# Two small transfers a step moved from SyncE's to ScalarE's queue, a part of the second norm moved behind c's copy on VectorE, and one more wait on GpSimd

## The chip, the cores and the metric

One core of one Trainium2 chip. The metric is the device time of one execution in microseconds. Before the change three runs took 949.96, 950.5 and 952.23 us, median 950.5.

## The reference

x is (16, 512, 256): 16 batches of 512 nodes with 256 features, adj is (512, 512) and sparse. All is float32. Two layers, each with a layer norm over its sum with its input:

```
x = LN(x + norm_adj @ (x @ W) + bias)            norm_adj = D^-1/2 adj D^-1/2
q, k, v = split(x @ w_qkv), 8 heads of 32
p = softmax(q k^T * scale, masked where adj == 0)
o = (p v) @ w_proj + b_proj
x = LN(x + o + (LN(o) * ln_gamma + ln_beta))
```

## The kernel before, in words

Each engine runs a program of its own, with waits on semaphores between them. The matrix products in fp32 are split in a high and a low part, and three products are summed (`split_sum`); so most results leave PSUM by a ScalarE copy (`..._hi`) and a VectorE remainder (`..._lo`).

**Steps and slots.** `run` goes over i = -2 to 17, and each step has 16 slots. Step i scores batch i, and beside it carries pieces of its neighbours by hand-written slot numbers: the graph layer of batch i+2 (`first`), norm, queries and keys of batch i+1 (`front`), the weighted sum for batch i-1 (`last`), and the projection with the second and third norm of batch i-2 (`back`).

**The softmax in two passes.** The 32 score tiles of a batch (128 x 512, two a slot) are multiplied (line 452), masked and reduced to a row maximum by VectorE (line 781), and ScalarE takes exponentials only for the row sums (line 597, two a slot). With maximum and log of the sum each row has a constant c. The scores are then computed again, transposed, with c and a row of ones as two more rows of the contraction: `score_t`, a mask matmul (line 472) and the product (line 476). ScalarE's exponential of this (`exp_t`, line 589, two a slot) is the finished weight. Three PSUM banks go round for it, so a `score_t` needs the exponentials of some tiles before. The first `score_t` of slot 12 needs the second exponential of slot 11; the second of slot 13 needs the first of slot 12.

**c, in two halves g of 16 columns.** `c_column` (VectorE, lines 757, 760, 762: a subtraction, a rounded copy, the remainder of it) stands in slot 9 for g = 0 and in slot 1 of the next step for g = 1. TensorE transposes it at the end of the same slot (`transpose_c`, line 460) in the bank turn of a score tile. VectorE copies it to SBUF in slot 10 or 2 (`c_row_copy`, line 771), ahead of its score tiles. Two DMAs of 8 KB (`load_c`, line 269) put it in two rows of the query stack. The first `score_t` of slot 12 or 4 needs them. TensorE's second score of slot 10 waits for c's copy, since it takes that bank (`wait_turn`, line 437).

**Queues.** SyncE's queue (SP in the profile) issues all DMAs in the order of its `step`. Ahead of `load_c(i, 0)` stand six transfers of 256 KB for the next batch's stacks (`load_stack`, line 284), 1.5 MB, and behind it `load_x(i+3, 0)` (line 261), 256 KB.

**VectorE around the change.** `ln2_add(back, h)` computes two tiles of the second norm: two instructions of line 843 and two of line 848, both with operands in SBUF. h = 0 stands in slot 8 and h = 1 in slot 9, behind the slot's score tiles. `ln3_stats` in slot 11 needs both, then ScalarE's `inverse_root(back, 2)` in slot 12 needs the statistics, ahead of that slot's `exp_t`. `z_lo_part` (line 728) stands in slot 10.

**GpSimd** does three additions a batch in two halves each: `add_bias` (943), `add_o` (960) and `add_beta` (970). `add_beta(i, 0)` and `(i, 1)` are in slots 10 and 12 of its own program and wait for `y` and for the `ln2_add` of batch i-2, whose buffer they reuse.

**ScalarE in slot 10 and 2**: `exp_row`, in slot 10 z's copy, in slot 2 v's copy, `exp_row`, then `exp_t`.

Of the kernel before, what the change touches and what calls it, by code (L numbers as in the profile page):

```python
# [5 lines left out]
def gcn_attention_resnorm_kernel(nc: bass.Bass, x, adj, w_gcn, b_gcn, w_qkv, w_proj, b_proj, ln_gamma, ln_beta, out):  # L6
# [24 lines left out]
    P = 128  # L31
# [3 lines left out]
    G = C  # L35
# [21 lines left out]
    def minus(b, k):  # L57
        return b - k if isinstance(b, int) else (b[0], b[1] - k)

    def live(b):  # L60
        return not isinstance(b, int) or 0 <= b < B

    def parity(b):
        return (b if isinstance(b, int) else b[1]) % 2
# [4 lines left out]
    def upto(per, b, k):  # L69

        return per * b + k if isinstance(b, int) else b[0] * (2 * per) + (per * b[1] + k)
# [14 lines left out]
    with ExitStack() as ctx:  # L86
# [131 lines left out]
        def unit_of_slot(i, s):  # L218

            return (i, s - 12) if s >= 12 else (minus(i, 1), s + 4)  # L220
# [16 lines left out]
        @block.sync  # L237
        def _(sp):
            for h in range(2):
                tiles = slice(2 * h, 2 * h + 2)  # L240
                sp.dma_start(adj_raw[:, tiles, :], adj.rearrange("(t p) m -> p t m", p=P)[:, tiles, :]).then_inc(adj_loaded[h], 16)
            sp.dma_start(x_raw[:, :, :], x_v[0][:, 0:2, :]).then_inc(x_loaded, 16)
            sp.dma_start(o[:, 2:4, :], x_v[0][:, 2:4, :]).then_inc(x_late, 16)
            sp.dma_start(wg_raw, w_gcn.rearrange("(c p) d -> p c d", p=P)).then_inc(g_loaded, 16)
            sp.dma_start(bias_g[:, :], b_gcn.partition_broadcast(P)).then_inc(g_loaded, 16)
            sp.dma_start(wp_raw, w_proj.rearrange("(c p) d -> p c d", p=P)).then_inc(w_loaded, 16)
            sp.dma_start(wq_raw, w_qkv.rearrange("(c p) d -> p c d", p=P)).then_inc(w_loaded, 16)
            for tile, row in ((bias_p, b_proj), (gamma, ln_gamma), (beta, ln_beta)):
                sp.dma_start(tile[:, :], row.partition_broadcast(P)).then_inc(w_loaded, 16)
            sp.wait_ge(ones_made, 1)  # L250
            for n in range(4):
                row = k_stack[n // 2][KS + n % 2:KS + n % 2 + 1, :, :].rearrange("o h n -> o (h n)")
                sp.dma_start(row.rearrange("o (a b) -> o a b", b=N // 8).bitcast(f32), ones[:, :]).then_inc(ones_loaded, 16)

            def load_x(b, h):

                if live(b):
                    free, biased = ahead(sp, upto(T, b, 2 * h)), ahead(sp, upto(2, b, h))
                    wait(sp, x_split, free)
                    wait(sp, xb_set, biased)  # L260
                    sp.dma_start(x_raw[:, :, :], x_v[index(b)][:, 2 * h:2 * h + 2, :]).then_inc(x_loaded, 16)

            def load_c(b, g):

                if live(b):
                    sp.wait_ge(c_rows_set, upto(G, b, g + 1))
                    for n in range(2):
                        row = q_stack[parity(b)][KS + n:KS + n + 1, g * J:(g + 1) * J, :]
                        sp.dma_start(row.rearrange("o j (t p) -> o (j t) p", p=P).bitcast(f32),
                                     c_rows[n * QUAD:(n + 1) * QUAD, :].bitcast(f32)).then_inc(c_loaded[g], 16)  # L270

            def load_stack(b, g, which):


                if live(b):
                    split = ahead(sp, upto(2 * G, b, 2 * g + which + 1))
                    free = ahead(sp, upto(2 * UNITS, minus(b, 2), (g + 1) * 2 * UNITS // G))
                    sp.wait_ge(qk_lo_set, split)
                    wait(sp, st_made, free)
                    stack = (q_stack, k_stack)[which][parity(b)]  # L280
                    done = (q_loaded, k_loaded)[which][parity(b)][g]
                    parts = ((stage_hi, stage_lo, stage_hi), (stage_hi, stage_hi, stage_lo))[which]
                    for n, part in enumerate(parts):
                        sp.dma_start(stack[n * HD:(n + 1) * HD, g * J:(g + 1) * J, :].bitcast(f32),
                                     part[:, which, :].bitcast(f32)).then_inc(done, 16)

            def store(b):
                if live(b):
                    given = ahead(sp, upto(T, b, T))
                    sp.wait_ge(res_set, given)  # L290
                    sp.dma_start(out_v[index(b)], o[:, :, :]).then_inc(stored, 16)

            def step(i):
                if i != 0:
                    load_stack(i, 1, 1)
                if i == 0:
                    load_stack(0, 1, 0)
                load_c(minus(i, 1), 1)
                if not first_step(i):
                    load_x(minus(i, -2), 1)  # L300
                if i == 0:
                    load_stack(0, 1, 1)
                load_stack(minus(i, -1), 0, 0)
                load_stack(minus(i, -1), 0, 1)
                load_c(i, 0)
                load_x(minus(i, -3), 0)
                if not filling(i):
                    load_stack(minus(i, -1), 1, 0)
                store(minus(i, 2))

            run(sp, step)
            sp.wait_ge(stored, 16 * B)

# [218 lines left out]
        def _(act):  # L532
# [49 lines left out]
            def exp_t(b, u):  # L582

                if live(b):
                    for n in range(2):
                        act.wait_ge(st_made, upto(2 * UNITS, b, 2 * u + n + 1))
                        if n == 0:
                            wait(act, av_made, upto(G * T, b, (u - PT_RING) // 2 + 1))
                        nc.scalar.activation(pt[:, (b * UNITS + u) % PT_RING, n, :], ps[:, st_bank(u, n)[0], :],  # L589
                                             ACT.Exp).then_inc(p_exp, 1)  # L590
# [15 lines left out]
            def inverse_root(b, n):  # L606

                if live(b):
# [5 lines left out]
                    act.wait_ge(root_sem, upto(per, b, at + 1))  # L614
                    nc.scalar.activation(root[n][:, :], root[n][:, :], ACT.Exp, scale=-0.5).then_inc(root_sem, 1)

            def step(i):
                first, front, last, back = minus(i, -2), minus(i, -1), minus(i, 1), minus(i, 2)
                for s in range(SLOTS):
                    exp_row(i if s else last, (2 * s - 2) % TILES)  # L620

                    if s == 0 and i != 0:
                        qk_hi(i, 1, 1)
                    if s in (1, 2):
                        v_copy(i, s - 1)
                    if s in (3, 4) and i == 0:
                        qk_hi(0, 1, s - 3)
                    if s == 5:
                        yt_hi_part(front, 0)
                        yt_hi_part(front, 1)  # L630
                    if s in (7, 8):
                        qk_hi(front, 0, s - 7)
                    if s == 13 and not filling(i):
                        qk_hi(front, 1, 0)
                    if s in (6, 14):
                        ot_round(last, (s - 6) // 8)
                    exp_row(i if s else last, (2 * s - 1) % TILES)
                    if s in (10, 12):
                        z_hi_part(first, (s - 10) // 2)
                    if s == 1:  # L640
                        inverse_root(front, 0)
                    if s == 7:
                        inverse_root(back, 1)
                    if s == 12:
                        inverse_root(back, 2)
                    exp_t(*unit_of_slot(i, s))
                    if s == 0:
                        ln_sum(last, 1)
                    if s == 8:
                        ln_sum(i, 0)  # L650
# [5 lines left out]
        def _(dve):  # L656
# [207 lines left out]
            def step(i):  # L864
                first, front, last, back = minus(i, -2), minus(i, -1), minus(i, 1), minus(i, 2)
                for s in range(SLOTS):
# [34 lines left out]
                        ln2_stats(back, s // 6)  # L901
                    if s == 7:
                        ln2_rstd(back)
                    if s in (8, 9):
                        ln2_add(back, s - 8)
                    if s == 11:
                        ln3_stats(back)
                    if s == 13:
# [16 lines left out]
        def _(pool):  # L925
# [37 lines left out]
            def add_beta(b, h):  # L963

                if live(b):
                    if h == 0:
                        pool.wait_ge(y_set, upto(T, b, T))
                    wait(pool, ln2_step, upto(LN2_STEPS, minus(b, 2), 16 + 4 * h))
                    tiles = slice(2 * h, 2 * h + 2)
                    nc.gpsimd.tensor_tensor(yb[:, parity(b), tiles, :], y[:, parity(b), tiles, :],  # L970
                                            beta[:, :].unsqueeze(1).to_broadcast([P, 2, D]), ALU.add).then_inc(yb_set, 1)
# [36 lines left out]
```

## Time and profile before

| | |
|---|---|
| median of three runs | 950.5 us |
| profiled execution, its own time | 953.49 us |
| its span | 951.7 us |
| mean granted TensorE clock | 0.969 |
| TensorE, VectorE, ScalarE, GpSimd busy | 92, 82, 79, 14% |
| DMA | 71.59 MB, mean 75 GB/s |
| line 762, VectorE | 32 times, 174 to 1141 ns |
| c's DMAs | 64 of 8 KB, 2.7 us to landing (median) |

A span begins with the first and ends with the last instruction; the time of a run is a little longer. A row of the timeline gives start, duration, engine, line, instruction, output and inputs, the count of instructions merged, and in brackets the idle time before it with what ended it, as inferred from semaphores. "issue" there means that no releaser was found, which can hide a DMA or another engine. PE is TensorE's matmul, PEld its weight loads, which show best when TensorE goes on, since a matmul's end is modelled. SPq is SyncE's DMA queue.

### The profile page before, as it was taken

The page shows a single profiled execution, that of the slowest core. Times are in us where ns is not written, and L with a number is a line of the kernel's source. Part 1 is how long each engine was busy: PE and PEld are TensorE (multiplying, and loading weights), DVE is VectorE, ACT ScalarE, POOL GpSimd, SP SyncE. Part 2 cuts the span into 40 slices and gives each one's busy share as a digit, 9 for nine tenths or more (in the row PEclk, how much of TensorE's full clock was granted, in tenths as well). Part 3 has the DMA queues.
Part 4 walks back from the last instruction along what each step waited for, and adds up shares of the span by engine and source line. Part 5 has one row for each costly group of instructions (what it writes and reads, how often), then busy time and mean ns, then how long its engine had stood idle before and what let it go on. Part 6 is the DMA issues. An engine that isn't in the chain of part 4 may idle for free. (4 is left out here: it accounts for less than half of the span.)

```text
span 951.7 us, 15590 instructions
## 1 busy us (share of the span) xinstructions
PE 871.3 (92%) x4684; PEld 561.0 (59%) x4684; DVE 776.5 (82%) x2384; ACT 756.5 (79%) x1875; POOL 132.5 (14%) x114
## 2 busy tenths in 40 slices
PE   5777999999999999999999999999999999979782
PEld 4654656656575666656575666657565666636341
DVE  6666676888889898888989898888989888786945
ACT  4145798888889888888889898888888888889961
POOL 4101010111112021111102011111102011111111
PEclk9977899999999999999999999999999999999997
DMA  5359435273655636274655627265554626264001
GB/s 157 52 70 124 68 59 81 45 99 67 79 90 83 97 51 102 41 105 75 79 90 76 102 44 104 45 95 85 79 90 68 103 44 99 36 83 75 8 17 44
DMA packets 49188, 71.59 MB, mean 75 GB/s; under 512 B 5329, under 2 KB 23761, under 8 KB 49105
## 3 DMA queue, kind: packets, MB, share of 16 engines
q1 hardware_dynamic: 49104, 70.60, 48.3%
q8 instruction: 38, 0.62, 0.3%
q14 instruction: 46, 0.37, 0.2%
HBM read 11.27 MB, written 8.39 MB: 21 GB/s over the span
## 5 line engine op out<-in xcount | busy, mean ns | idle before, releaser
L597 ACT ACTIVATE neg_s<-neg_s,neg_max 128x512 f32<-128x512 f32 x512 | 369.7, 724 | 83.9 <-DVE neg_max L781 82.1
L781 DVE CUSTOM_DVE_ANT_0 neg_s<-ps,negmask 128x512 f32<-128x512 f32 x512 | 332.7, 685 | 60.0 <-issue 33.1
L589 ACT ACTIVATE pt<-ps 128x512 f32<-128x512 f32 x512 | 275.2, 593 | 19.7 <-PE ps L476 19.7
L476 PE MATMUL ps<-q_stack,k_stack 98*128 98x512 f32 x512 | 269.1, 583 | 9.1 <-DMA q_stack<-c_rows 9.0
L472 PE MATMUL ps<-negmask_t,ident_b 128*128 128x512 bf16 x512 | 200.1, 391 | 10.3 <-ACT pt L589 10.3
L452 PE MATMUL ps<-k_stack,q_stack 96*128 96x512 f32 x512 | 178.2, 419 | 22.8 <-DVE c_rows L771 10.8
L452 PEld LDWEIGHTS ps<-k_stack,q_stack 96*128 96x128 f32 x512 | 99.0, 194 | 63.4 <-DVE neg_max L781 18.5
L472 PEld LDWEIGHTS ps<-negmask_t,ident_b 128*128 128x128 bf16 x512 | 49.5, 97 | 126.9 <-issue 71.8
L489 PE MATMUL ps<-pt,v 128*32 128x512 f32 x1024 | 123.8, 601 | 0.0
L476 PEld LDWEIGHTS ps<-q_stack,k_stack 98*128 98x128 f32 x512 | 102.9, 201 | 13.1 <-issue 12.6
L597 ACT ACTIVATION_READ_ACCUMULATOR neg_s<-neg_s,neg_max 128x1 f32 x512 | 101.1, 197 | 0.0
L960 POOL TENSOR_TENSOR yb<-yb,o 128x512 f32<-128x512 f32 x32 | 41.1, 1285 | 309.2 <-DVE o L724 309.2
L943 POOL TENSOR_TENSOR xb<-x_raw,bias_g 128x512 f32<-128x512 f32 x31 | 40.0, 1290 | 274.8 <-DVE y L714 198.8
L970 POOL TENSOR_TENSOR yb<-y,beta 128x512 f32<-128x512 f32 x32 | 41.4, 1295 | 210.4 <-DVE o L848 210.4
L743 DVE SCALAR_TENSOR_TENSOR stage_lo<-ps,stage_hi 128x512 fp32r<-128x512 f32 x64 | 44.2, 690 | 24.6 <-ACT stage_hi L568 24.6
L489 PEld LDWEIGHTS ps<-pt,v 128*32 128x32 f32 x1024 | 26.7, 109 | 61.5 <-issue 58.5
L353 PE MATMUL ps<-at_hi,x_hi 128*128 128x512 f32 x128 | 52.7, 412 | 4.3 <-DVE at_lo L666 2.2
L321 PE MATMUL ps<-yt_hi,wq_hi 128*128 128x512 f32 x128 | 52.9, 413 | 1.7 <-DVE yt_lo L728 1.7
L321 PE MATMUL ps<-yt_lo,wq_hi 128*128 128x512 f32 x128 | 52.6, 411 | 0.0
L321 PE MATMUL ps<-yt_hi,wq_lo 128*128 128x512 f32 x128 | 52.6, 411 | 0.0
L353 PE MATMUL ps<-at_hi,x_lo 128*128 128x512 f32 x128 | 51.2, 400 | 0.0
L353 PE MATMUL ps<-at_lo,x_hi 128*128 128x512 f32 x128 | 51.0, 398 | 0.0
(96 smaller groups left out, 1418.6 us busy)
## 6 DMA issues: line engine op xcount, KB each, us to landing
q_stack<-stage_hi SPq DMA_DIRECT2D x64, 256.0 KB, 5.4
k_stack<-stage_hi SPq DMA_DIRECT2D x64, 256.0 KB, 7.7
q_stack<-stage_lo SPq DMA_DIRECT2D x32, 256.0 KB, 5.6
k_stack<-stage_lo SPq DMA_DIRECT2D x32, 256.0 KB, 9.9
out<-o SPq DMA_DIRECT2D x16, 512.0 KB, 6.0
x_raw<-in_x SPq DMA_DIRECT2D x31, 256.0 KB, 3.7
pt<-in_adj SPq DMA_DIRECT2D x2, 512.0 KB, 4.4
q_stack<-c_rows SPq DMA_DIRECT2D x64, 8.0 KB, 2.7
```

The source lines that it names most:

```text
L321: last = nc.tensor.matmul(dst, a, b, start=n == 0, stop=n == len(terms) - 1)
L353: last = nc.tensor.matmul(ps[:, misc_bank(c), :], p, q, start=half == 0 and n == 0, stop=half == 1 and n == len(terms) - 1)
L452: nc.tensor.matmul(ps[:, SA + turn % 2, :], q_stack[parity(b)][0:KS, g * J + j, t * P:(t + 1) * P], k_stack[parity(b)][0:KS, g * J + j, :] ...
L472: nc.tensor.matmul(ps[:, bank, :], ident_b[:, :], negmask_t[:, m, :], start=True, stop=False)
L476: nc.tensor.matmul(ps[:, bank, :], k_stack[parity(b)][0:KC, h, m * P:(m + 1) * P], q_stack[parity(b)][0:KC, h, :], start=False, stop=True) ...
L489: last = nc.tensor.matmul(ps[j * HD:(j + 1) * HD, AV, :], v[:, parity(b), m, h * HD:(h + 1) * HD], pt[:, u % PT_RING, j % 2, :], start=m = ...
L589: nc.scalar.activation(pt[:, (b * UNITS + u) % PT_RING, n, :], ps[:, st_bank(u, n)[0], :], ACT.Exp).then_inc(p_exp, 1)
L597: nc.scalar.activation(neg_s[:, (b * TILES + k) % MS_RING, :], neg_s[:, (b * TILES + k) % MS_RING, :], ACT.Exp, bias=neg_max[:, parity(b), ...
L743: nc.vector.scalar_tensor_tensor(stage_lo[:, which, :], ps[:, misc_bank(2 * g + which), :], (SCALE, 1.0)[which], stage_hi[:, which, :].bit ...
L781: nc.vector.tensor_tensor_reduce(out=neg_s[:, (b * TILES + k) % MS_RING, :], in0=ps[:, SA + (k if k < 4 else k + 1 if k < 20 else k + 2) % ...
L960: nc.gpsimd.tensor_tensor(yb[:, parity(b), tiles, :], yb[:, parity(b), tiles, :], o[:, tiles, :], ALU.add).then_inc(yo_set, 1)
L970: nc.gpsimd.tensor_tensor(yb[:, parity(b), tiles, :], y[:, parity(b), tiles, :], beta[:, :].unsqueeze(1).to_broadcast([P, 2, D]), ALU.add) ...
```

## The change

`load_c` goes from SyncE's program to ScalarE's, where it is called in slot 2 and 10 behind `exp_t`. VectorE's `ln2_add(back, 1)` goes from slot 9 to slot 10, still behind the score tiles of its slot and behind `z_lo_part`. GpSimd's `add_beta` also waits until c's column of the half g = 0 is done (the third `c_step` of the batch).

```diff
@@ SyncE
-            def load_c(b, g):
-                if live(b):
-                    sp.wait_ge(c_rows_set, upto(G, b, g + 1))
-                    for n in range(2):
-                        row = q_stack[parity(b)][KS + n:KS + n + 1, g * J:(g + 1) * J, :]
-                        sp.dma_start(row.rearrange("o j (t p) -> o (j t) p", p=P).bitcast(f32),
-                                     c_rows[n * QUAD:(n + 1) * QUAD, :].bitcast(f32)).then_inc(c_loaded[g], 16)
...
-                load_c(minus(i, 1), 1)
                 if not first_step(i):
                     load_x(minus(i, -2), 1)
...
                 load_stack(minus(i, -1), 0, 1)
-                load_c(i, 0)
                 load_x(minus(i, -3), 0)
@@ ScalarE
+            def load_c(b, g):
+                if live(b):
+                    act.wait_ge(c_rows_set, upto(G, b, g + 1))
+                    for n in range(2):
+                        row = q_stack[parity(b)][KS + n:KS + n + 1, g * J:(g + 1) * J, :]
+                        act.dma_start(row.rearrange("o j (t p) -> o (j t) p", p=P).bitcast(f32),
+                                      c_rows[n * QUAD:(n + 1) * QUAD, :].bitcast(f32)).then_inc(c_loaded[g], 16)
...
                     exp_t(*unit_of_slot(i, s))
+                    if s == 2:
+                        load_c(last, 1)
+                    if s == 10:
+                        load_c(i, 0)
@@ VectorE
-                    if s in (8, 9):
-                        ln2_add(back, s - 8)
+                    if s in (8, 10):
+                        ln2_add(back, s // 2 - 4)
@@ GpSimd, add_beta
                     wait(pool, ln2_step, upto(LN2_STEPS, minus(b, 2), 16 + 4 * h))
+                    pool.wait_ge(c_step, upto(3 * G, b, 3))
```

## Rows read from the trace of the kernel before

**Rows 1.** The page's first part: busy time, share and instructions of each engine.

```profile
PE 871.3 (92%) x4684; PEld 561.0 (59%) x4684; DVE 776.5 (82%) x2384; ACT 756.5 (79%) x1875; POOL 132.5 (14%) x114
```

**Rows 2.** The waits: who waited for whom, us in total, times, longest.

```profile
PEld ps L452 <- DVE c_rows L771: 17.3, 15, 1.3
PE ps L476 <- DMA q_stack<-c_rows: 9.0, 7, 4.2
```

**Rows 3.** Line 762 by lines, batches 2 to 15; then VectorE's timeline, both halves.

```profile
L762 DVE TENSOR_TENSOR c_parts<-c_col,c_parts 128x16 fp32r<-128x16 f32 x27 | 18.2, 675 | 0.9
...
409.04 1.14 DVE L762 TENSOR_TENSOR c_parts<-c_col,c_parts 128x16 fp32r<-128x16 f32 x1
...
411.32 0.87 DVE L843 SCALAR_TENSOR_TENSOR o<-o,mean_var,gamma 128x256 f32<-128x256 f32 x2
...
412.91 0.27 DVE L771 CAST c_rows<-ps 32x128 fp32r<-32x128 f32 x1
413.11 0.67 DVE L781 CUSTOM_DVE_ANT_0 neg_s<-ps,negmask 128x512 f32<-128x512 f32 x1
...
416.43 0.69 DVE L781 CUSTOM_DVE_ANT_0 neg_s<-ps,negmask 128x512 f32<-128x512 f32 x1 [1.25 <-issue]
...
436.40 0.18 DVE L762 TENSOR_TENSOR c_parts<-c_col,c_parts 128x16 fp32r<-128x16 f32 x1
```

**Rows 4.** GpSimd's timeline of the same slots.

```profile
408.85 1.29 POOL L970 TENSOR_TENSOR yb<-y,beta 128x512 f32<-128x512 f32 x1 [11.51 <-DVE o L848]
413.06 1.28 POOL L970 TENSOR_TENSOR yb<-y,beta 128x512 f32<-128x512 f32 x1 [2.92 <-DVE o L848]
```

**Rows 5.** TensorE's weight loads, slots 9 to 12 of the same step.

```profile
410.90 0.10 PEld L460 LDWEIGHTS ps<-ident,c_parts 128*32 128x32 f32 x1 [0.15 <-issue]
...
411.81 0.19 PEld L452 LDWEIGHTS ps<-k_stack,q_stack 96*128 96x128 f32 x1
413.23 0.19 PEld L452 LDWEIGHTS ps<-k_stack,q_stack 96*128 96x128 f32 x1 [1.23 <-DVE c_rows L771]
...
417.75 0.10 PEld L472 LDWEIGHTS ps<-negmask_t,ident_b 128*128 128x128 bf16 x1 [0.26 <-issue]
418.86 0.19 PEld L476 LDWEIGHTS ps<-q_stack,k_stack 98*128 98x128 f32 x1 [1.01 <-issue]
```

**Rows 6.** TensorE's weight loads one step earlier: slots 10, 12 and 13.

```profile
359.58 0.19 PEld L452 LDWEIGHTS ps<-k_stack,q_stack 96*128 96x128 f32 x1 [1.23 <-DVE c_rows L771]
...
364.42 0.19 PEld L476 LDWEIGHTS ps<-q_stack,k_stack 98*128 98x128 f32 x1 [0.22 <-issue]
...
367.53 0.10 PEld L472 LDWEIGHTS ps<-negmask_t,ident_b 128*128 128x128 bf16 x1 [0.25 <-ACT pt L589]
```

**Rows 7.** SyncE's queue; c's issues; landing from 413.21, then from 494.04 (g = 1).

```profile
413.21 1.21 SPq L269 DMA_DIRECT2D q_stack<-c_rows  x2
...
L269 SPq DMA_DIRECT2D q_stack<-c_rows x64: 503/587/1404, 87.3 to 912.1; - x64
...
DMA to landing us min/median/max: 4.3/4.6/4.9
...
DMA to landing us min/median/max: 1.8/1.8/1.8
```

**Rows 8.** ScalarE's timeline: exp_t of slots 10, 12 and 2, and a row exponential in slot 4.

```profile
412.73 1.07 ACT L589 ACTIVATE pt<-ps 128x512 f32<-128x512 f32 x2
...
420.06 1.07 ACT L589 ACTIVATE pt<-ps 128x512 f32<-128x512 f32 x2
...
441.14 1.07 ACT L589 ACTIVATE pt<-ps 128x512 f32<-128x512 f32 x2
...
445.73 0.72 ACT L597 ACTIVATE neg_s<-neg_s,neg_max 128x512 f32<-128x512 f32 x1 [1.14 <-DVE neg_max L781]
```

**Rows 9.** Batch 0: TensorE's weight load; windows (busy by engine, granted clock, DMA share, GB/s).

```profile
95.47 0.29 PEld L476 LDWEIGHTS ps<-q_stack,k_stack 98*128 98x128 f32 x1 [4.47 <-issue]
...
94.30:101.10 6.80, 5.60 (x13) 3.66 (x13) 1.92 (x5) 2.52 (x6) 0.00 (x0) 0.50 0.03 8
```

## The prediction

> **What bounds the kernel now.** I read the page's engines first [rows 1]: TensorE is busy for 92% of the span, VectorE for 82%, ScalarE for 79%, GpSimd for 14%. With three engines so full, the question is where TensorE stops. The view of waits [rows 2] names two stops that the change touches: weight loads of the scores (line 452) that wait for c's copy (line 771), 17.3 us in 15 times, and transposed scores (line 476) that wait for c's transfer, 9.0 us in 7 times, 4.2 of them at once. Both belong to one chain, which I followed in the timeline of one batch's step: c's column (757 to 762), TensorE's transpose (460), VectorE's copy (771), the transfer (269), and the first transposed score of slot 12.
>
> The half g = 0, VectorE [rows 3]: the subtraction of line 762 takes 1.14 us, where in the other half it takes 0.18. Of 27 between batches 2 and 15, the mean is 675 ns, so 14 are long ones (14 x 1.14 + 13 x 0.18 = 18.2 us). GpSimd's addition of beta started 0.19 us before it [rows 4] and ends when it ends. After two score tiles VectorE does the second half of the norm's additions (411.32 to 412.91), and only then c's copy. TensorE [rows 5] has loaded the transpose at 410.90, so c's copy could go at about 411.4. The second score of slot 10 needs the bank that c leaves: it is loaded at 413.23 after 1.23 us of waiting, where 412.04 was possible (the pair's first at 411.81, and 0.23 for one 512-column matmul). Slot 12 begins at 417.75, and its score waits 1.01 us for the transfer.
>
> In another step [rows 6] the same load waits only 0.22 us (364.42). A step lasts 53.65 us (359.58 to 413.23). So c's landing is always just late, and at times by 1 us. The transfer says why [rows 7]: issued at 413.21 by SP, the pair lands after 4.3 and 4.9 us, in the other half after 1.8 us. The 4.3 to 4.9 fall where 1.5 MB of stacks are under way on SP's queue, ahead of c.
>
> **The change, part by part.**
>
> c's copy ahead of the additions: at about 411.4 in place of 412.91. The waiting score goes at 412.04. The next matmuls overlapped with the wait by some 0.1 us, so slot 12 begins about 1.06 us earlier, at 416.69.
>
> GpSimd's wait: line 762 shrinks from 1.14 to 0.18. The next score tile started 1.06 us after it, and 0.15 after the short one [rows 3], so VectorE and behind it ScalarE's exponentials of slot 10 come 0.91 us earlier. TensorE's transpose does not: its place behind the aggregation sets it. Beta's addition now runs beside score tiles that read PSUM and one SBUF operand; one such (413.11) took 0.67 us beside GpSimd's second addition [rows 3, 4]. Its second half starts near 416.0, beside two such tiles again. Behind GpSimd's wait stand only later additions, and its idle times are long. Cost nothing; its idle time hides it.
>
> The additions moved: 1.59 us go from before c's copy to behind the tiles of slot 10. VectorE there: the slot's first tile starts 0.76 us after its weights are loaded (411.81, so 412.57), the second tile, z's remainder and the additions follow at 0.61, 0.61 and 0.61, then 1.59: slot 11 starts at 416.0, where it started at 416.43 after 1.25 us of idle [rows 3]. The cover is that idle. VectorE gains only 0.43 us, less than TensorE's 1.06, and then becomes the late one: the statistics of the third norm follow without a gap, ScalarE waits for them, and its exponentials of slot 12 move from 420.06 [rows 8] to 419.63, their first half ending at 420.2. TensorE's second score_t of slot 13 needs that: it goes at 420.28 and not at the 419.93 that TensorE alone would allow. In the good step it is at 367.53 + 53.65 = 421.18. **Gain 0.9 us a step.** From there TensorE led before, and its lead is kept to the next step.
>
> The transfers on ScalarE's queue: four issues a step are added to ScalarE, and none is seen on it. The nearest rows are SP's: 503 to 1404 ns, median 587 [rows 7]; a pair takes 1.21. I take 1.21 a pair; the ends are 0 and 2.8. At g = 0 ScalarE ends slot 10's exponentials near 412.9 (412.73 + 1.07 - 0.91), issues until 414.1, does two row exponentials (0.72 each) by 415.5, and slot 11's exponentials (1.07) by 416.6 [rows 8]. Slot 12's first score_t needs their second half, and wants 416.69: it just fits. At g = 1 the pair goes behind exponentials that end at 442.2, until 443.4; ScalarE had 1.14 us of idle at 445.73 to absorb it. It lands by 442.8 + 1.8 = 444.6, before slot 4 needs it (about 445.5). Cost nothing, but without spare room.
>
> The landing at g = 0: the second issue starts near 413.5. On a queue of its own c's lines wait only for what each DMA engine has in hand. Ends: 1.8 us (idle queue) and 4.9. I take 2.5 to 3, nearer the first, since c is 8 KB; it then lands by 416.5, before 416.69. That ends the late landings as well. Outside batch 0 they are 9.0 - 4.2 = 4.8 us [rows 2]. A step with a 1.01 wait lasted 0.79 more at that load than one with 0.22, so I count four fifths, 3.8 us.
>
> SP's queue: its x load no longer stands behind c. It went behind the pair, at 413.21 + 1.21 = 414.4 at the soonest [rows 7]; now it goes right behind the k stacks, some us sooner, and its 256 KB are ahead of c in time. With its own queue for c this costs nothing.
>
> Batch 0: TensorE waits 4.47 us (to 95.47), then the granted clock is 0.50, its 1.2 GHz level, from 94.3 to 101.1, with 5.60 us of TensorE busy; ahead of the fall stands that wait [rows 9]. c will be issued behind z's copy, near 88.1 and 88.7, and land near 91.4, against a need at 91.0: 4.1 us gained. If the idle stretch goes, so does the half clock: up to 2.8 us, of which I take 2.3.
>
> Last full step: ScalarE bounds it after slot 12, so its share of the gain may go and 1.2 us of issue with it: 13 steps count, less 0.5.
>
> **Sum:** 13 x 0.9 = 11.7, less 0.5; 3.8; 4.1 + 2.3. That is 21.4. Every margin above is of tenths, and some steps will miss one, so I take 20.5. The profiled execution took 953.5 us, so 933.0; it stands 3.0 above the median of 950.5, hence **930.0**.
>
> A rule speaks against this. The Trainium skill (DMA: Bandwidth & Descriptors, section Issuing engines are not separate DMA queues) says that DMAs from different engines share the same 16 DMA engines, and that issuing from several saves only issue time. By it alone the landing would stay; that is rival 1. The same page (Queues, rings and completion order) says that each DMA engine alternates between its queue rows packet by packet, which would give the sum above. No row here shows two busy queues side by side.
>
> **The rivals.**
>
> 1. Slower: c's transfer gains nothing on the other queue, and the x load, now ahead of it, delays it. For it: the DMA engines are shared, and c's time to land is 4.3 to 4.9 in all steady steps. Against: c alone takes 1.8, and 8 KB need not wait for 1.5 MB in another queue. Place: slot 12. Price: x's 256 KB at the stack rate (1.5 MB in some 12 us) are 2 us, at best 1; c's landing, now about 364.2 in the good step, comes 1 us later and TensorE with it, 14 times: +14, nothing elsewhere: 964. It decides where the second transfer takes over 4.4 us from its issue (413.47 to 417.9).
>
> 2. No difference: an issue costs ScalarE 1.3 us or more (the 1404 ns row). Then slot 11's exponentials end at 418 and TensorE starts slot 12 as late as before; g = 1 costs some tenths as well. +8 for that, -10 from late landings and batch 0: 949. Against it: the median row.
>
> 3. Half the gain: VectorE's or ScalarE's chain, now with no idle left in slots 10 to 12, loses tenths more. 0.3 a step, 4 us, with 3.8 and 6.4: 14, so 936 to 939; a landing of 3.5 to 4 us gives the same.
>
> **Chances and range.** Forecast 0.52 (own range 924 to 935), rival 3 0.26 (to 946), rival 2 0.09, rival 1 0.13. A measurement of this kernel can tell 0.3%, 2.9 us, from no change. Faster 0.77, same 0.09, slower 0.14. The lower end, 923, is TensorE's full 1.28 us a step (1.06, and the 0.22 at slot 12): 13 x 1.28, with 3.8 and 6.4, is 26.8, and 923.7. The upper end, 948, takes in rival 3 and leaves out rival 1 and part of rival 2.
>
> **What would show it.** Line 762 at 0.18 us in all 32; no wait for line 771 at line 452; c's landing under 3 us at g = 0; ScalarE's pair of issues at 1.2 us; steps near 52.7 us; in batch 0 no long wait at line 476 and no half clock near 95. A landing above 4.4 us at g = 0, or gaps of over 2 us on ScalarE behind slot 10, would make it wrong.

## The result, and the profile after

The changed kernel takes 965.6 us (median of 5 runs), beside 952.2 us for the kernel before on the same chip (5 runs): ratio 1.0127, interval 1.0112 to 1.0142, so some 12 us slower by the ratio and 13 by the medians. The forecast was 930 of 950.5, range 923 to 948. The profiled execution took 963.8 us, its span is 962.0.

Line numbers have moved with the function: in the kernel after, the subtraction 762 is 764, c's copy 771 is 773, the transposed score 476 is 465, and c's transfer is line 612.

The waits of the changed kernel (who waited for whom: us in total, times, longest):

```profile
DVE c_rows L773 <- PE ps L449: 36.9, 30, 2.4
...
PE ps L465 <- DMA q_stack<-c_rows: 31.3, 15, 4.5
```

TensorE's wait for c's copy (17.3 us in [rows 2]) is gone; VectorE now waits for TensorE's transpose instead. But the wait for c's transfer has gone from 9.0 us in 7 times to 31.3 in 15.

VectorE's timeline of the step that answers to [rows 3], and the duration of line 764 over all 32 (min/median/max):

```profile
415.38 0.17 DVE L764 TENSOR_TENSOR c_parts<-c_col,c_parts 128x16 fp32r<-128x16 f32 x1
...
417.62 0.28 DVE L773 CAST c_rows<-ps 32x128 fp32r<-32x128 f32 x1 [0.79 <-PE ps L449]
...
420.70 0.87 DVE L845 SCALAR_TENSOR_TENSOR o<-o,mean_var,gamma 128x256 f32<-128x256 f32 x2
...
422.29 0.68 DVE L783 CUSTOM_DVE_ANT_0 neg_s<-ps,negmask 128x512 f32<-128x512 f32 x1
...
L764 DVE TENSOR_TENSOR c_parts<-c_col,c_parts x32: 174/175/177, 83.8 to 921.0; 128x16 fp32r<-128x16 f32 x32
```

```profile
417.09 0.10 PEld L449 LDWEIGHTS ps<-ident,c_parts 128*32 128x32 f32 x1
418.11 0.42 PEld L441 LDWEIGHTS ps<-k_stack,q_stack 96*128 96x128 f32 x2
...
425.34 0.19 PEld L465 LDWEIGHTS ps<-q_stack,k_stack 98*128 98x128 f32 x1 [2.27 <-issue]
```

The second fence is TensorE's weight loads of the same slots, to be read beside [rows 5]. All that was forecast of VectorE, GpSimd and TensorE up to slot 11 is there: the subtraction takes 0.17 us, the copy comes 0.53 us after the transpose's weights (2.0 before), the pair of scores is loaded without a gap, the additions stand behind. Then the first transposed score of slot 12 waits 2.27 us, where it waited 0.22 or 1.01 before.

ScalarE's timeline with its DMA queue, and SyncE's queue:

```profile
418.17 0.58 ACT L578 ACTIVATE pt<-ps 128x512 f32<-128x512 f32 x1
418.55 0.51 ACTq L612 DMA_DIRECT2D q_stack<-c_rows  x1
418.64 0.59 ACT L578 ACTIVATE pt<-ps 128x512 f32<-128x512 f32 x1
419.09 0.61 ACTq L612 DMA_DIRECT2D q_stack<-c_rows  x1
419.75 0.72 ACT L586 ACTIVATE neg_s<-neg_s,neg_max 128x512 f32<-128x512 f32 x1 [0.51 <-DVE neg_max L783]
```

```profile
412.27 1.19 SPq L275 DMA_DIRECT2D k_stack<-stage_hi  x2
413.51 0.61 SPq L275 DMA_DIRECT2D k_stack<-stage_lo  x1
414.22 0.54 SPq L261 DMA_DIRECT2D x_raw<-in_x  x1
```

Time from issue to landing (min/median/max), of c's pair issued at 418.55 and 419.09, then of the x load issued at 414.22:

```profile
DMA to landing us min/median/max: 6.1/6.1/6.1
...
DMA to landing us min/median/max: 10.3/10.3/10.3
```

ScalarE issues c while its exponentials still run, and idles 0.51 us behind them. The x load is issued 4.3 us ahead of c and lands at 424.5; c lands at 425.2 and TensorE goes on at 425.34. c has a queue of its own and yet lands last. The DMA queues of the changed kernel in two stretches, 418.5 to 423.5 and 423.5 to 424.2 (queue: packets, MB, share of 16 engines; q1 is SyncE's, q10 ScalarE's), show when c was served:

```profile
q1 hardware_dynamic: 469, 0.67, 107.1%
```

```profile
q1 hardware_dynamic: 58, 0.04, 23.0%
q10 hardware_dynamic: 64, 0.02, 11.3%
```

In the 5 us after c's first issue 469 packets of SyncE's queue go by and none of ScalarE's. c's 64 packets come when the x load is at its end.

### The profile page after: what moved, and what is told of

Its sections match the earlier page's. It is cut to its first block, busy times and chain, and to the rows that moved or that the text cites. A ratio compares the mean times of both kernels' runs of the same rounds, so it can differ in the third digit from the quotient of the medians.

```text
span 962.0 us, 15606 instructions
## 1 busy us (share of the span) xinstructions
PE 869.1 (90%) x4684; PEld 562.1 (58%) x4684; DVE 763.2 (79%) x2384; ACT 758.4 (79%) x1875; POOL 131.8 (14%) x114
## 4 chain that ended last, share of the span: by engine, by line
PE 49%; DVE 17%; ACT 16%; DMA 12%; issue 5%; ACTq 1%; SPq 0%; DVEq 0%
PE ps L310 20%; DMA q_stack<-c_rows 9%; ACT neg_s L586 8%; PE ps L465 8%; PE ps L441 7%; PE ps L461 7%; PE ps L478 7%; DVE neg_s L783 6%; ACT pt L578 3%; DVE stats L790 2%; ACT yt_hi L547 1%; DVE o L850 1%; DVE o L845 1%; DMA k_stack<-stage_lo 1%; DMA x_raw<-in_x 1%
## 5 line engine op out<-in xcount | busy, mean ns | idle before, releaser
L465 PE MATMUL ps<-q_stack,k_stack 98*128 98x512 f32 x512 | 271.5, 588 | 31.4 <-DMA q_stack<-c_rows 31.3
L441 PE MATMUL ps<-k_stack,q_stack 96*128 96x512 f32 x512 | 174.5, 415 | 12.8 <-DVE neg_max L783 6.1
L310 PE MATMUL ps<-yt_hi,wq_hi 128*128 128x512 f32 x128 | 53.7, 419 | 1.7 <-DVE yt_lo L730 1.7
```

The costliest lines, as they stand in the source:

```text
L310: last = nc.tensor.matmul(dst, a, b, start=n == 0, stop=n == len(terms) - 1)
L441: nc.tensor.matmul(ps[:, SA + turn % 2, :], q_stack[parity(b)][0:KS, g * J + j, t * P:(t + 1) * P], k_stack[parity(b)][0:KS, g * J + j, :] ...
L465: nc.tensor.matmul(ps[:, bank, :], k_stack[parity(b)][0:KC, h, m * P:(m + 1) * P], q_stack[parity(b)][0:KC, h, :], start=False, stop=True) ...
```

## The experiments

Times are medians, ratios those to the kernel before on the same chip, with 95% intervals. "Landing" is the time from a transfer's issue to its landing. The step is the mean distance of the subtraction's starts (line 762 at g = 0) in the profiled execution, batches 2 to 13; it is 53.92 us before and 54.96 after.

**e1: the VectorE and GpSimd parts alone.** c stays on SyncE's queue, ahead of the x load.

```diff
-                    if s in (8, 9):
-                        ln2_add(back, s - 8)
+                    if s in (8, 10):
+                        ln2_add(back, s // 2 - 4)
...
+                    pool.wait_ge(c_step, upto(3 * G, b, 3))
```

> VectorE's and GpSimd's part alone, c's transfers left on SyncE's queue ahead of the x load. Theory T (c's lines are served in the order of issue, whichever of the two queues they are on; the x load that the change put ahead of c makes it late): c lands as the k stacks are through, about as before, line 762 is short and TensorE's wait for the copy gone; slot 12 waits about 1 us for the landing; ratio 0.985 to 0.997. Theory M (the loss comes from the moved additions and GpSimd's wait, VectorE's chain of slots 10 to 13 being late): slower by at least half of the change's loss, 1.006 or more.

953.0 us, ratio 1.0004 (0.9992 to 1.0017). Neither theory's range holds it: there is no loss, so theory M falls, but no gain either. The copy's lead was lost whole at the landing, which for one pair of g = 0 is:

```profile
DMA to landing us min/median/max: 5.8/5.9/6.0
```

It was 4.3 to 4.9 [rows 7]: c is issued over a microsecond sooner in the step and lands at about the same point, when the stacks are through. I had expected 3 us of gain at least; the step went from 53.92 to 53.70.

**e2: the queue alone.** The changed kernel with the additions back in slot 9 and without GpSimd's wait.

```diff
-                    if s in (8, 10):
-                        ln2_add(back, s // 2 - 4)
+                    if s in (8, 9):
+                        ln2_add(back, s - 8)
...
-                    pool.wait_ge(c_step, upto(3 * G, b, 3))
```

> c's transfers on ScalarE's queue alone, VectorE and GpSimd as before. T: the landing at g = 0 is over 5.5 us from the issue and comes at the same point of the step as in the changed kernel, since the x load still goes ahead of it: ratio 1.010 to 1.016, as the whole change. M: 1.000 to 1.006.

961.7 us, 1.0107 (1.0092 to 1.0122), step 54.54. As T said; the landing of one pair is 5.1 to 5.2 us. The loss comes with the queue's part of the change.

**e3: the whole change, the x load behind c.**

```diff
+                if live(i):
+                    sp.wait_ge(c_loaded[0], upto(32, i, 32))
                 load_x(minus(i, -3), 0)
```

> The whole change, and SyncE issues the x load of the slot only when c has landed. T: c waits for the k stacks alone, some 1.2 us less than in the changed kernel; the landing falls from 6.1 to about 4.8 us and the time to 0.985 to 1.000. A theory in which ScalarE's queue is simply served worse, or its issue late, whatever stands in SyncE's queue: no change against the changed kernel, 1.010 or more.

950.3 us, 0.9975 (0.9959 to 0.9991), landing 4.9 to 5.2. c is on ScalarE's queue as in the changed kernel, and the loss is gone: it is not that queue that costs, but the x load that stands ahead of c on the other.

**e4: as e1, and c ahead of the k stack on SyncE's queue.**

```diff
-                load_stack(minus(i, -1), 0, 1)
                 load_c(i, 0)
+                load_stack(minus(i, -1), 0, 1)
                 load_x(minus(i, -3), 0)
```

> VectorE's and GpSimd's part, c on SyncE's queue and issued ahead of the k stack (three transfers of 256 KB) of the slot, which then waits for c's copy. T: only the q stack is ahead of c, and it is nearly through by then: c lands in 1.8 to 3 us at g = 0, TensorE doesn't wait for it in slot 12, steps of about 52.7 us, batch 0's wait of 4.5 us gone: ratio 0.975 to 0.982. If the k stack, now some 6 us later, is late for its own use or holds SyncE's later issues, steps gain less, 0.985 to 1.0.

926.4 us, 0.9737 (0.9713 to 0.976), just past the better end of what I expected. SyncE's queue, the landing of the pair of g = 0, and the one TensorE wait over the usual in slots 9 to 13:

```profile
394.33 1.21 SPq L269 DMA_DIRECT2D q_stack<-c_rows  x2
395.64 1.27 SPq L284 DMA_DIRECT2D k_stack<-stage_hi  x2
396.95 0.61 SPq L284 DMA_DIRECT2D k_stack<-stage_lo  x1
397.66 0.54 SPq L261 DMA_DIRECT2D x_raw<-in_x  x1
```

```profile
DMA to landing us min/median/max: 1.8/1.8/1.9
```

```profile
402.94 0.10 PEld L472 LDWEIGHTS ps<-negmask_t,ident_b 128*128 128x128 bf16 x1 [0.57 <-ACT pt L589]
```

c lands in 1.8 us, slot 12 does not wait, and the step is 52.71 us. The wait that is left, 0.57 where 0.25 is usual, is that of slot 13 for ScalarE's exponentials of slot 12. Here stands the step that the prediction had worked out for the change (53.65 - 0.9 = 52.7, with TensorE held in slot 13).

**e5: the whole change with c on ScalarE's queue, k stack and x load issued once c has landed.**

```diff
+                if live(i):
+                    sp.wait_ge(c_loaded[0], upto(32, i, 32))
                 load_stack(minus(i, -1), 0, 1)
                 load_x(minus(i, -3), 0)
```

> The whole change, c on ScalarE's queue, and SyncE issues the k stack and the x load of the slot only when c has landed. T (order of issue decides, whichever queue): c finds only the q stack ahead, lands in 1.8 to 3 us, and the kernel is as fast as with c on SyncE's queue ahead of the k stack (0.9737), within 0.004 of it. If an issue on ScalarE costs it time after all: 0.98 or more.

925.9 us, 0.9712 (0.9695 to 0.9728), landing 1.8 to 1.9, step 52.71. The intervals of e4 and e5 overlap and the steps are equal: these runs show no difference by queue once c is ahead of the stacks.

**e6: c issued by GpSimd.** The changed kernel, with `load_c` in GpSimd's program, slots 2 and 11 (`nc.gpsimd.dma_start`); SyncE's queue is the changed kernel's.

```diff
-                        act.dma_start(row.rearrange("o j (t p) -> o (j t) p", p=P).bitcast(f32),
+                        nc.gpsimd.dma_start(row.rearrange("o j (t p) -> o (j t) p", p=P).bitcast(f32),
...
+                    if s == 2:
+                        load_c(minus(i, 1), 1)
+                    if s == 11:
+                        load_c(i, 0)
                     if s in (1, 6) and not first_step(i):
                         add_bias(first, s // 6)
```

> The whole change, but c's transfers are issued by GpSimd, in slots 2 and 11; SyncE's queue is that of the changed kernel, k stack and x load ahead of c in time. T1 (the two hardware queues share one order of service ahead of the DMA engines; the engines themselves alternate between queues): c's lines pass the stacks, landing in 2 to 3.5 us, ratio 0.975 to 0.985. T2 (the engines serve all queues in order of issue): landing 5.5 us or more at g = 0, 1.005 to 1.015.

966.4 us, 1.0126 (1.0091 to 1.0162). GpSimd's row, then the landing of this pair:

```profile
415.40 1.01 POOL L969 DMA_DIRECT2D q_stack<-c_rows  x2 [1.22 <-DVE c_rows L760]
```

```profile
DMA to landing us min/median/max: 6.3/6.4/6.5
```

Landing and time are those of T2. The profile's page lists these as software transfers, in queue 0; they do not pass the stacks either.

**e7: the order alone.** The kernel before with e4's diff of SyncE's queue and nothing else.

> The kernel before, with c issued ahead of the k stack on SyncE's queue and nothing else. T: landing 1.8 to 3 us; gone are the late landings, the 0.22 us of the good steps and batch 0's wait, together some 13 us: 0.984 to 0.989; the wait for c's copy at line 452 (17 us) stays. If instead the order alone earns the whole 0.9737, the additions and GpSimd's wait are worth nothing.

938.3 us, 0.9833 (0.9814 to 0.9853), step 53.46. The wait for c's copy stays (18.0 us in 15 times). It earned a little more than the 13 us that I expected.

**e8: the kernel before with the x load ahead of c on SyncE's queue.**

```diff
-                load_c(i, 0)
                 load_x(minus(i, -3), 0)
+                load_c(i, 0)
```

> The kernel before, with the x load issued ahead of c on SyncE's queue and nothing else. T: this is what the move to ScalarE's queue did to the order, so the ratio is that of the move alone (1.0107), 1.007 to 1.014, without ScalarE's queue. If the move cost by something else, on ScalarE or by a slow queue: 1.000 to 1.005.

962.0 us, 1.0096 (1.0077 to 1.0114); a pair's landing is 4.8 to 5.0 us. TensorE's wait for c, 9.0 us in 7 times before:

```profile
PE ps L476 <- DMA q_stack<-c_rows: 18.9, 14, 6.1
```

ScalarE has no DMA here, and the time is that of e2 within the intervals: the move to the other queue costs what one line in SyncE's order costs.

**e9 and e10: the order with one of the other two parts.** e9 has the moved additions without GpSimd's wait, e10 the wait without the moved additions.

> c ahead of the k stack on SyncE's queue with the moved additions, without GpSimd's wait. With all three the ratio was 0.9737, with the order alone 0.9833. If GpSimd's wait earns nothing by itself (TensorE's transpose does not wait for line 762, as the prediction has it): within 0.002 of 0.9737; line 762 at 1.14 us in 14 of 32. If it earns its 0.9 us a step: 0.985.

> c ahead of the k stack with GpSimd's wait, the additions ahead of c's copy as before. They then start 0.9 us sooner, c's copy comes at about 412.0 of the step of before in place of 412.9, and TensorE's wait of 1.23 us shrinks to 0.3: 0.974 to 0.978, so nearly all of what the moved additions earn. If the copy's place behind the additions is what counts: 0.981 to 0.984.

e9: 929.8 us, 0.9766 (0.9747 to 0.9785). e10: 926.2, 0.9729 (0.9713 to 0.9745). With c ahead of the k stack, by step and ratio:

| | step, us | ratio |
|---|---|---|
| order alone (e7) | 53.46 | 0.9833 |
| and the additions moved (e9) | 52.73 | 0.9766 |
| and GpSimd's wait (e10) | 52.62 | 0.9729 |
| and both (e4) | 52.71 | 0.9737 |

Each of the two earns 0.7 to 0.8 us a step, both together no more. The waits of e10 show how GpSimd's wait does it: the additions start sooner, so the copy behind them does.

```profile
PEld ps L452 <- DVE c_rows L771: 7.9, 15, 1.4
```

It is 18.0 in e7. The 0.5 us a batch that is left does not lengthen the step: e4 is without this wait, and its step is no shorter. That TensorE would otherwise wait as long in slot 13 is my reading, not shown. e9 lies 0.0009 outside the 0.002 that I gave it around e4, but its step is that of e4 and the intervals overlap. e9 and e10 are 0.0037 apart, with intervals that do not touch: e9's steady steps are 0.11 us longer, and its batch 0 takes 46.0 us where e10's takes 45.4.

**e11: as e5, the k stack waiting for c's copy only.**

```diff
-                    sp.wait_ge(c_loaded[0], upto(32, i, 32))
+                    sp.wait_ge(c_rows_set, upto(G, i, 1))
```

> As e5_act_c_before_k, but SyncE's k stack waits for c's copy only, not for its landing. SyncE then issues its first transfer some 0.3 us after the copy, ScalarE its pair 0.9 us after it: the k stack's first or second transfer of 256 KB is ahead of c by 0.6 us in time of issue. T2 (order of issue across queues): c waits for one or two of them, landing 3.5 to 6 us after its issue at g = 0, ratio 0.975 to 0.99, clearly behind 0.9712. If queues are served in turn when their transfers are that close: landing 1.8 to 2.5 us, 0.971.

954.3 us, 1.0036 (1.0016 to 1.0057). SyncE's queue, ScalarE's, and c's landing:

```profile
408.98 1.19 SPq L275 DMA_DIRECT2D k_stack<-stage_hi  x2
410.22 0.84 SPq L275 DMA_DIRECT2D k_stack<-stage_lo  x1
```

```profile
409.60 0.52 ACTq L614 DMA_DIRECT2D q_stack<-c_rows  x1
...
410.15 0.61 ACTq L614 DMA_DIRECT2D q_stack<-c_rows  x1
```

```profile
DMA to landing us min/median/max: 4.0/4.8/5.6
```

The merged row of the k stack holds two issues of 0.6 us each. c's first transfer, issued 0.6 us behind the first of them, lands in 4.0 us; c's second, with both of them ahead, lands in 5.6. That is 2 and 4 us more than the 1.8 with nothing ahead, so some 2 us for each 256 KB in front. The landing is as expected of T2, but the time is worse than the range that I gave: TensorE's wait for c's transfer is 26.0 us in 16 times.

**e12: e5 with the additions back in slot 9.**

> As e5_act_c_before_k (c on ScalarE's queue, k stack and x load issued when c has landed, GpSimd's wait), with the additions back in slot 9. On SyncE's queue the additions' place made no difference (0.9729 against 0.9737), since what TensorE gains in slot 10 VectorE loses ahead of slot 13. If that holds here: steps of 52.6 us, ratio 0.969 to 0.973. If the later copy makes c's issue on ScalarE late for slot 12: 0.975 or more.

924.7 us, 0.9702 (0.968 to 0.9725), step 52.62: the fastest kernel of this study, by its interval not to be told from e5.

## Why the prediction was wrong

**The step that failed** is the one on the landing at g = 0: "On a queue of its own c's lines wait only for what each DMA engine has in hand", with "I take 2.5 to 3, nearer the first, since c is 8 KB". It took 6.1 us. c landed only behind what had been issued before it on the other queue, also where it came from GpSimd (e6). The bounds of 1.8 and 4.9 did not hold it either: the upper one was a landing ahead of the x load, and the same change put the x load in front.

**"With its own queue for c this costs nothing"**, on the x load, fell with it. This was the place of the loss: e8 puts the x load ahead and changes nothing else, and loses 1.0%; e3 keeps the rest of the change, holds back only the x load, and is 0.25% faster than before. Rival 1 named this mechanism and place. It gave +14 us and 964, with a chance of 0.13; the runs show a loss of 12 to 13 us. That its price came so near is in part luck: it put the delay at 1 us in each step, the middle one of the steps 2 to 13 went from 53.7 to 54.5 us, 0.8 more, and the slow clock in batch 3, told below, made up most of the rest. The rival was held unlikely by an argument ("8 KB need not wait for 1.5 MB in another queue") for which no row stood. The trace before spoke for the rival: the landings of g = 0 in batches 1 to 13 were all 4.0 us or more.

**The Trainium skill on it.** The rule that spoke against the change (the Trainium skill, DMA: Bandwidth & Descriptors, section Issuing engines are not separate DMA queues), that issuing from several engines saves only issue time, agrees with e2 and e8, and with e4 and e5: at one order of issue the queue made no difference. The Trainium skill's other rule (same page, section Queues, rings and completion order), that a DMA engine takes turns between queue rows packet by packet, was taken to let c pass. The changed kernel shows no such turns: 469 packets of one queue, and none of the other in the time. The measurement decides for this case; whether c's packets already stood ready at the engines in that time is not seen in the trace.

**Batch 0** failed by the same step. c was issued at 86.2 and 86.8, sooner than forecast, but landed after 7.9 and 7.7 us. TensorE's wait there is 4.74 us (4.47 before) and the half clock stays; its 6.4 us were not earned. In e4 and e5, with c ahead, batch 0's step is 45.4 and 45.3 us in place of 53.1, more than my 6.4. There the half clock goes with the wait, as forecast: in e5 the granted clock from 90 to 106 us is 1.00, where it was 0.79 before. There was also one new loss: in batch 3 the wait for c was 3.14 us (to 257.45), and the granted clock was at the 1.2 GHz level behind it, for 6.8 us in which TensorE was busy for 6.62. That step is 58.56 us long, the longest of all. The wait, and that stretch of the changed kernel (busy by engine, granted clock, DMA share, GB/s):

```profile
257.45 0.28 PEld L465 LDWEIGHTS ps<-q_stack,k_stack 98*128 98x128 f32 x1 [3.14 <-issue]
...
257.30:264.10 6.80, 6.62 (x16) 4.36 (x17) 2.60 (x6) 3.53 (x8) 0.00 (x0) 0.50 0.00 1
```

**What held.** Line 762 short in all 32, the copy at once behind the transpose, TensorE's wait for it gone, beta's additions without visible cost (the score tile beside the first took 0.69 us). The cost of the issue on ScalarE was put as 1.21 us in its stream; the pair took 1.12 us, most of it beside the exponentials, with 0.51 us of idle behind them. e5, with these issues, is no slower than e4 without them, so rival 2 had no ground. The account of what the rest is worth, 0.9 us off the good step of 53.65 with VectorE's statistics and ScalarE behind them as the next bound, is that of e4 to the tenth. It was right for a kernel in which c is ahead of the stacks; of the 0.9, the order alone gives 0.2 (e7, 53.46) and the other edits the rest.

**What was not told apart there** is that the additions and GpSimd's wait are two ways to the same 0.8 us. The prediction gave the gain to the move of the additions and none to the wait; e9 and e10 show that either does it, where the landing allows.

**What stays open** is where the order is kept: in the DMA engines or ahead of them. The runs show it for all three issuing engines and for landings of 4 to some 8 us, no more. Why e9 is the slower of e9 and e10 is open as well.

## What to carry to other kernels

Give a small urgent transfer its place by time of issue; another queue did not help it here: look for what is issued ahead of it on any queue, and hold back the large transfers that are not urgent until it has landed. Here that order alone earned 1.7%, and the other edits, worth nothing without it (e1), then earned another 0.7 to 1.3%. Before taking a transfer off a queue, look at what stood behind it there: here that moved ahead. And where the trace has no row for a mechanism that carries the sum, price both of its ends with all that the change itself alters.

## What the runs showed of the hardware

Transfers issued from ScalarE's and from GpSimd's queue landed only behind SyncE's backlog of up to four transfers of 256 KB: 6.1 and 6.4 us in place of 1.8. One such transfer issued 0.6 us ahead on the other queue made it 4.0, two made it 5.6. ScalarE's issues, mostly of 0.5 to 0.6 us each (longest 1.27), ran beside its activation instructions. GpSimd's issues took 0.51 us each, and in the other half of the step its transfers landed no later than the others' (1.6 us at best, 1.8 from SyncE). In the changed kernel a TensorE wait of 3.14 us (to 257.45) was followed by 6.8 us at the lower clock level and one of 2.08 us (to 369.19) by 3.4 us, while one of 2.27 us (to 425.34) was not.
